# A relational graph layer: 240 of its 784 edge columns sorted by source tile on the chip, the rest gathered

**Profiler page.** The page is one execution under the profiler, slowest core; times in us unless marked ns, Lnnn a source line. Parts: engine busy times, 40 slices in busy tenths (PEclk is TensorE's granted clock), DMA queues, the critical chain, the costliest instruction groups (busy, mean ns, idle before and its releaser), DMA issues.

```text
span 3097.4 us, 65749 instructions
## 1 busy us (share of the span) xinstructions
PE 2030.3 (66%) x18482; PEld 1327.8 (43%) x18533; DVE 1909.1 (62%) x6966; ACT 799.1 (26%) x1562; POOL 1524.6 (49%) x1618
## 2 busy tenths in 40 slices
PE   4999988856111111111109999978888888888887
PEld 2222288555111111111109999974444444444444
DVE  7999965366555455555557666675555555555555
ACT  3777750232000000000000000014444444444442
POOL 4000000077777777777750000026777777777774
PEclk9999989865555555555559999979999999999998
DMA  1000000111111111111110000013333333333332
GB/s 29 0 0 0 0 3 4 67 20 21 20 20 19 20 19 20 20 20 19 20 13 2 2 2 2 2 28 51 52 53 52 52 52 53 52 53 52 53 52 35
DMA packets 201945, 81.65 MB, mean 26 GB/s; under 512 B 147816, under 2 KB 201432, under 8 KB 201824
## 3 DMA queue, kind: packets, MB, share of 16 engines
q0 software_dynamic: 50176, 38.64, 9.4%
q1 hardware_dynamic: 151648, 41.21, 6.6%
HBM read 73.17 MB, written 6.53 MB: 26 GB/s over the span
## 4 chain that ended last, share of the span: by engine, by line
POOL 35%; PE 31%; issue 24%; DVE 5%; DMA 2%; ACT 2%; POOLq 1%; DVEq 0%; SPq 0%; ACTq 0%
POOL scr L485 18%; POOL adj L497 17%; PE psum L589 13%; PE psum L536 7%; PE psum L543 3%; PE psum L584 2%; DMA scr<-msg_table,scr 2%; ACT adj L804 1%; PE psum L626 1%; PE psum L617 1%; PE psum L566 1%; PE psum L713 1%; PE psum L691 1%; DVE adj L934 1%; PE psum L723 0%
## 5 line engine op out<-in xcount | busy, mean ns | idle before, releaser
L485 POOL DMA_INDIRECT scr<-msg_table,scr x784 | 750.4, 957 | 798.9 <-issue 792.8
L497 POOL DMA_INDIRECT adj<-node_table,adj x784 | 742.0, 946 | 721.3 <-issue 706.2
L637 PE MATMUL psum<-scr 128*128 128x48 bf16 x2352 | 128.6, 215 | 784.8 <-DVEq L1140 784.8
L637 PEld LDWEIGHTS psum<-scr 128*128 128x128 bf16 x2352 | 103.2, 116 | 812.7 <-DVEq L1140 812.7
L589 PE MATMUL psum<-scr,adj 128*128 128x144 bf16 x6600 | 414.5, 226 | 0.0
L589 PEld LDWEIGHTS psum<-scr,adj 128*128 128x128 f16 x6600 | 412.9, 98 | 0.0
L1005 DVE TENSOR_SCALAR scr<-iota_code,scr 128x500 f16<-128x500 f16 x784 | 290.8, 484 | 1.0 <-DVE scr L997 1.0
L830 ACT COPY scr<-idx_msg 128x4 uint32 (+1 forms) x196 | 37.6, 193 | 904.3 <-PE psum L637 902.3
L795 ACT ACTIVATE adj<-psum 128x500 f32 x392 | 237.8, 607 | 103.7 <-PE psum L543 96.1
L1306 DVE CAST adj<-psum 128x192 bf16<-128x192 f32 x196 | 70.1, 358 | 300.8 <-PE psum L729 300.8
L536 PE MATMUL psum<-scr 128*128 128x500 f16 x784 | 235.5, 382 | 15.9 <-DVE scr L1007 9.5
(11 more groups left out here) (221 smaller groups left out, 2888.1 us busy)
## 6 DMA issues: line engine op xcount, KB each, us to landing
adj<-rel_rows SPq DMA_DIRECT2D x196, 128.0 KB
scr<-msg_table,scr POOLq DMA_INDIRECT x784, 2.4
adj<-node_table,adj POOLq DMA_INDIRECT x784
adj<-in_edge_attr_dram SPq DMA_DIRECT2D x390, 16.0 KB
msg_table<-scr SPq DMA_DIRECT2D x25, 192.0 KB, 1.8
node_table<-adj SPq DMA_DIRECT2D x1, 600.0 KB, 5.1
x<-in_x_dram SPq DMA_DIRECT2D x1, 576.0 KB
out_dram<-x SPq DMA_DIRECT2D x2, 288.0 KB
```

Of the source, the lines that this page charges most:

```text
L485: pool.indirect_dma_start(out=GM[:, k, t * D:(t + 1) * D], out_offset=None, in_=msg_table, in_offset=bass.IndirectOffsetOnAxis(ap=IDX[:, k ...
L497: pool.indirect_dma_start(out=G3[:, k, t, 0:D], out_offset=None, in_=node_table, in_offset=bass.IndirectOffsetOnAxis(ap=IDX3[:, k, t:t + 1 ...
L637: last = nc.tensor.matmul(psum[:, 4 + k % 2, 0:D], lhsT=OH1[:, k % 2, t, :], rhs=GP[:, k % 2, t, j, :], start=(t == 0 and j == 0), stop=(t ...
```

**Timings so far.**

| what | value |
|---|---|
| median of 3 executions | 3103.14 us (3101.51 to 3108.14) |
| the profiled execution's own time | 3099.24 us |
| its span in the profile | 3097.4 us |
| mean granted TensorE clock | 0.813 |
| TensorE (PE) busy | 2030.3 us, 66% |
| VectorE (DVE) busy | 1909.1 us, 62% |
| ScalarE (ACT) busy | 799.1 us, 26% |
| GpSimd (POOL) busy | 1524.6 us, 49% |
| gathers of layer 2 on GpSimd | 784, 957 ns each |
| gathers of layer 4 on GpSimd | 784, 946 ns each |

**Task.**

```python
h = jnp.maximum(_layernorm(x, axis=-1), 0.0)
h1 = jax.nn.relu(jnp.einsum('ni,rij->nrj', h, weight1) + bias1)   # 8 relations
h2 = jnp.einsum('nrj,rjo->nro', h1, weight2)
msg = h2[src, rel_type] * norm                                    # 100000 x 48
agg = jax.ops.segment_sum(msg, dst, num_segments=3125)
x = x + jax.nn.relu(agg + bias2)
```

**Modification.** The edges of the first 240 columns are sorted by the tile of their source node while the adjacency is built. GpSimd makes a mask for each of the 25 source tiles, TensorE counts and ranks by matmuls with a triangular matrix between its steps of the build, and ScalarE and GpSimd turn this into a slot for every edge. GpSimd then scatters one 8-byte record per edge (destination, relation and source row in one number, and the weight) with 240 indirect DMAs into a table of 272 columns in HBM, in which each source tile begins a new column. The table is read back, VectorE unpacks it during the feature matmuls of layer 2, and TensorE transposes it.

In layer 2 each of the 272 sorted columns loads the whole 128 x 384 block of its source tile with a plain DMA from SyncE. A transposed one-hot matmul picks a row of the block for every edge, ScalarE multiplies each of the 8 relations of that row by a mask that holds the weight, VectorE adds the 8 up, and TensorE sums by destination. The other 544 columns are gathered as before, two sorted columns beside each group of four. For these, the weight moves into the one-hot matrix, and TensorE multiplies in f32 instead of in three bf16 parts. The first 196 of the 392 steps of the build are written out instead of looped. The diff, cut to its core:

```diff
+SC = 240
+SH = SC // 2
+ST = SC + NT + 7
+SG = ST // 4
+UG = (NC - SC) // 4
+BODY = UG // 4
...
+HOOKED = 7
...
+            sp.wait_ge(s_srowout, 48)
+            sp.wait_ge(s_most1, 1)
+            most1 = sp.value_load(passes[0:1, 3:4], min_val=0, max_val=BLANK)
+            tables = msg_table.rearrange("(n e) f -> n (e f)", e=REL)
+            q_reg = [sp.alloc_register(f"sp_q{k}") for k in range(4)]
+            with sp.Fori(0, most1 // 2 + 1) as p:
+                with sp.Fori(0, SG) as i:
+                    n = sp.snap(p * SG + i)
+                    sp.wait_ge(s_goht, n + 1)
+                    sp.dma_start(RROW, src_rows[bass.ds(i * 4, 4), :].rearrange("a b -> (a b)").partition_broadcast(P)).then_inc(s_rb, 16)
+                    sp.load(q_reg, base_all[32:33, bass.ds(i * 4, 4)])
+                    for j in range(4):
+                        q = sp.snap(q_reg[j], min_val=0, max_val=NT - 1)
+                        sp.wait_ge(s_gg, sp.snap(n * 4) + (j + 1))
+                        sp.dma_start(TB[:, j % 2, :], tables[bass.ds(q * P, P), :]).then_inc(s_tb[j % 2], 16)
+            sp.wait_ge(s_l1done, 1)
+            sp.dma_start(rel_b[:, PADC:], rel_save).then_inc(s_relback, 16)
...
+            def buckets(j, done):
+                for e, b in enumerate(range(2 * j, min(NT, 2 * j + 2))):
+                    last = nc.gpsimd.tensor_scalar(BR[:, j % 2, e, :], q_c[:, 0:SC], float(b * QS), None, ALU.is_equal)
+                last.then_inc(done, 1)
+            for j in range(PAIRB):
+                if j >= 2:
+                    pool.wait_ge(s_bfree, j - 1)
+                buckets(j, s_bp)
...
+            def ranks(j):
+                w = min(NT, 2 * j + 2) - 2 * j
+                pool.wait_ge(s_rankc, j + 1)
+                L.do(nc.gpsimd.tensor_tensor(SEV[:, 0:w, :], SEV[:, 0:w, :], BR[:, j % 2, 0:w, :], ALU.mult))
+                L.do(nc.gpsimd.tensor_tensor(RANK[:, 0:w, :], RANK[:, 0:w, :], SEV[:, 0:w, :], ALU.add))
+                pool.sem_inc(s_rankfree, 1)
+            for j in range(PAIRB):
+                if j >= 2:
+                    pool.wait_ge(s_rank, j - 1)
+                buckets(j, s_bq)
+                if j:
+                    ranks(j - 1)
+            ranks(PAIRB - 1)
+            L.do(nc.gpsimd.tensor_tensor(RANK[:, 0, :], RANK[:, 0, :], RANK[:, 1, :], ALU.add))
+            L.do(nc.gpsimd.tensor_copy(idx_msg[:, PADC:ST], RANK[:, 0, :]))
+            pool.sem_inc(s_slots, 1)
+            for c0, c1, frec in FREC:
+                for c in range(c0, c1):
+                    pool.indirect_dma_start(out=rec_table, out_offset=bass.IndirectOffsetOnAxis(ap=idx_msg[:, PADC + c:PADC + c + 1], axis=0),
+                                            in_=frec[:, c - c0, :], in_offset=None).then_inc(s_scat, 16)
+            pool.wait_ge(s_scat, 16 * SC)
+            for k, (j0, j1) in enumerate(SROWS):
+                pool.dma_start(BACK[k][0:j1 - j0, :], rec_table[j0 * P:j1 * P, :].rearrange("(j s) f -> j (s f)", s=P)).then_inc(s_back, 16)
+            pool.wait_ge(s_srow, 1)
+            for k, (j0, j1) in enumerate(SROWS):
+                pool.dma_start(src_rows[j0:j1, :], SROW[0:j1 - j0, k, :]).then_inc(s_srowout, 16)
...
+            def gather(k, g):
+                pool.wait_ge(s_idx, g + (k + 1))
+                pool.wait_ge(s_seg, g + (k + 1))
+                pool.sem_inc(s_mark, 1)
+                for t in range(4):
+                    pool.indirect_dma_start(out=GM[:, k, t * D:(t + 1) * D], out_offset=None, in_=msg_table,
+                                            in_offset=bass.IndirectOffsetOnAxis(ap=IDX[:, k, t:t + 1], axis=0)).then_inc(s_gath[k], 16)
+            for k in range(4):
+                gather(k, 0)
...
+            def totals(j):
+                pe.wait_ge(s_bp, j + 1)
+                for e, b in enumerate(range(2 * j, min(NT, 2 * j + 2))):
+                    for h in range(2):
+                        last = nc.tensor.matmul(psum[0:SH, 0, h * NT + b:h * NT + b + 1], lhsT=BR[:, j % 2, e, h * SH:(h + 1) * SH], rhs=onesh[:, 0:1], start=True, stop=True)
+                last.then_inc(s_bfree, 1)
...
+            def rank(j):
+                pe.wait_ge(s_hilo, 2)
+                pe.wait_ge(s_bq, j + 1)
+                if j >= 2:
+                    pe.wait_ge(s_rankc, j - 1)
+                for e, b in enumerate(range(2 * j, min(NT, 2 * j + 2))):
+                    out = psum[:, 2 + j % 2, e * SC:(e + 1) * SC]
+                    pick = identh[0:NT, b:b + 1].broadcast_to((NT, P))
+                    nc.tensor.matmul(out, lhsT=TRI, rhs=BR[:, j % 2, e, :], start=True, stop=False)
+                    nc.tensor.matmul(out, lhsT=pick, rhs=HI, start=False, stop=False)
+                    last = nc.tensor.matmul(out, lhsT=pick, rhs=LO, start=False, stop=True)
+                last.then_inc(s_rank, 1)
+            def between(at):
+                if 28 <= at and (at - 28) % 4 == 0 and (at - 28) // 4 < PAIRB:
+                    totals((at - 28) // 4)
+                if at == 88:
+                    offsets()
+                if at == 98:
+                    starts()
+                if 112 <= at and (at - 112) % 6 == 0 and (at - 112) // 6 < PAIRB:
+                    rank((at - 112) // 6)
...
+            def segments(k, g, used):
+                pe.wait_ge(s_woh, g + 1)
+                pe.wait_ge(s_gath[k], used)
+                pe.wait_ge(s_acc, g + 2)
+                pe.sem_inc(s_mark, 1)
                 for t in range(4):
-                    for j in range(3):
-                        last = nc.tensor.matmul(psum[:, 4 + k % 2, 0:D], lhsT=OH1[:, k % 2, t, :],
-                                                rhs=GP[:, k % 2, t, j, :], start=(t == 0 and j == 0), stop=(t == 3 and j == 2))
+                    last = nc.tensor.matmul(psum[:, 4, 0:D], lhsT=OH1[:, k % 2, t, :],
+                                            rhs=GM[:, k, t * D:(t + 1) * D], start=(t == 0), stop=(t == 3))
                 last.then_inc(s_seg, 1)
-
-            for j in range(PEEL):
+            def tile_segment(u, e):
+                pe.wait_ge(s_gw, e + 3)
+                pe.wait_ge(s_gacc, e + (2 - u))
+                pe.sem_inc(s_mark, 1)
+                nc.tensor.matmul(psum[:, 5, 64 * u:64 * u + D], lhsT=OHD[:, u, :], rhs=WG[:, u, :], start=True, stop=True).then_inc(s_gseg, 1)
+            def tile_gather(t, n, e, used):
+                pe.wait_ge(s_goht, n + 2)
+                pe.wait_ge(s_tb[t % 2], used)
+                pe.wait_ge(s_gtmp, e + 1)
+                pe.sem_inc(s_mark, 1)
+                nc.tensor.matmul(psum[:, 6 + t % 2, 0:REL * D], lhsT=OHT1[:, t * P:(t + 1) * P], rhs=TB[:, t % 2, :], start=True, stop=True).then_inc(s_gg, 1)
+            def body1(b, first=False, extra=None):
+                at = (lambda v: v) if isinstance(b, int) else pe.snap
+                g, e, n, used, tused = at(b * 4), at(b * 8), at(b * 2), at(b * 64), at(b * 64)
+                for k in range(4):
+                    if extra:
+                        extra(b * 4 + k)
+                    if not (first and k == 0):
+                        segments((k - 1) % 4, g + (k - 1), used + (64 if k else 0))
+                    for u in range(2):
+                        tile_gather(2 * (k % 2) + u, n + k // 2, e + (2 * k + u), tused + (16 * k + 16))
+                    if not (first and k < 2):
+                        for u in range(2):
+                            tile_segment(u, e + (2 * k - 4 + u))
...
+                act.wait_ge(s_seg, g + 1)
+                nc.scalar.copy(IDX[:, k, :], idx_msg[:, cut(c, 4)]).then_inc(s_idx, 1)
+            def pick(u, t, s, n, e):
+                act.wait_ge(s_gg, e + 3)
+                act.wait_ge(s_gmask, n + 1)
+                act.wait_ge(s_gw, e + 1)
+                for r in range(REL):
+                    last = nc.scalar.activation(TMP1[:, u, r * D:(r + 1) * D], psum[:, 6 + u, r * D:(r + 1) * D], ACT.Copy, scale=MG[:, s, t, r:r + 1])
+                last.then_inc(s_gtmp, 1)
+            def body1(i, b, last=False, extra=None):
+                at = (lambda v: v) if isinstance(b, int) else act.snap
+                g, e, n = at(b * 4), at(b * 8), at(b * 2)
+                c = at(i * 16) if not isinstance(i, int) else i * 16
+                for k in range(4):
+                    if extra:
+                        extra(b * 4 + k)
+                    if not (last and k):
+                        stage1((k + 3) % 4, c + (ST + 4 * (k + 3)), g + (k + 3))
+                    for u in range(2):
+                        pick(u, 2 * (k % 2) + u, k // 2, n + k // 2, e + (2 * k + u))
...
+            def sorted_rows():
+                dve.wait_ge(s_back, 48)
+                for k, (j0, j1) in enumerate(SROWS):
+                    m = j1 - j0
+                    v, vi = BACK[k][0:m, 0:256:2], MINT[0:m, :].bitcast(I32)
+                    V.do(vec.tensor_scalar(MINT[0:m, :], v, 0.0, ROUND, ALU.is_lt, ALU.mult))
```

(207 more changed lines are left out.)

344 lines of the change are left out of this document (230 added, 114 removed).

**After the run.** New time over old: 1.3388, so slower.

The changed kernel takes 4155.73 us (median of 4; 4148.52 to 4159.72) beside 3102.32 us before: a ratio of 1.3388, 95% interval 1.3361 to 1.3414. The profiled execution took 4159.72 us, with a span of 4157.9 us and a mean granted clock of 0.777.

A forecast was written before the change was run, and what follows sets the result against it. GpSimd's gathers were taken to pace layer 2, with TensorE and VectorE filling the build: -302 us gathers, +75 work beside them, +35 build, +12 unpacking = -180 us, so 2923 us, between 2830 and 3035.

The forecast's parts named there:

- 544 gathers left: Layer 2: 544 of 784 gathers remain at 1.262 us each, 687 us, 302 us less.
- The charge for the work beside the gathers: Layer 2: two sorted tiles added beside each group of four gathers cost 0.55 us per group on average, 75 us.
- The half clock: Layer 2: TensorE's added matmuls take about 2.8 us per group, but up to 5.6 us at the half clock.
- The build, charged with 35 us: Build: some 125 small TensorE matmuls and about 100 GpSimd operations beside busy TensorE and VectorE cost 35 us.
- Unpacking, charged with 12 us: Before the gathers: VectorE's unpacking of the sorted columns costs some 12 us.
- The scatters: GpSimd's 240 scatters take 303 us, from near 230 to near 535 us, ahead of the first gather at 611 us.
- The rival that was named, 3159 us: Strongest way to a slower kernel: longer build, late scatters and slow lockstep give 3159 us; slower had chance 0.11.
- slow lockstep of 6.5 us: Slower case, layer 2: lockstep takes 6.5 us per group, 884 us, saving only 104 us.
- build grown by 60 us: Slower case, build: VectorE's work holds up GpSimd, so the build grows by 60 us.
- 100 us lost to late scatters: Slower case, before layer 2's gathers: the scatters end 100 us too late.
- gathers that fall away: Layer 2: fewer gathers, 544 left of 784, save 302 us.

**Why the prediction was wrong.**

The forecast was 2923 us (2830 to 3035); measured were 4155.73 us.

- **Main cause: "544 gathers left" was false, because layer 2 is walked through twice.** The number of walks is a value that the kernel computes from its data, and the change made it depend on the sorted columns too. One column of 272, which holds edges of the last source tile (53 nodes instead of 128), spreads over destinations 161 to 272 and so over three windows of 64 instead of two, and that makes all 34 loop bodies with all gathers, loads and picks run again. With the count taken from the gathered columns alone the kernel took 3156.6 us, some 1000 us less; with only that one column left out of the count it took 3151.7 us. The prediction read the gathers that one walk holds off the diff, and never asked which data the number of walks comes from.
- **The charge for the work beside the gathers, 0.55 us per group or 75 us, was the second failure.** One walk's gathers took 973.6 us and not 687 + 75 = 762 us: the charge measures 973.6 - 687 = 287 us. The prediction did say that ScalarE, TensorE and VectorE wait for each other in order, but it priced each engine by itself (3.3 us, 2.8 to 5.6 us) against GpSimd's 5.05 us per group. What sets the pace is a ring in which TensorE and VectorE take turns, and there the times add up: 1.71 + 2.69 + 0.60 us on TensorE and 1.81 + 0.34 us on VectorE make 7.15 us, while no engine is busy over 70%. With nothing changed but the place of two steps within the order (tile matmuls ahead of block matmuls, the addition ahead of the messages), one walk took 2870.8 us instead of 3156.6 us, and 5.21 us per group instead of 7.17 us; a group whose matmuls all ran at the lower clock took 5.25 us instead of 7.15 us, so the order does it without the clock's rise.
- **The half clock was seen and its size was about right.** The granted clock in layer 2 was 0.56, close to the lower of the two levels (1.2 and 2.4 GHz), and TensorE's 5.0 us of the ring are near the 5.6 us that the prediction gave as its upper bound. The charge should have gone on from there, because VectorE's 2.15 us come on top.
- **The build, charged with 35 us, took 40 us more**: ScalarE's last write of the adjacency starts at 429.3 instead of 389.5 us. **Unpacking, charged with 12 us,** came out at its size: the first gather came 51.1 us later, 39.8 us from the build and 11.3 us in the stretch after it, where VectorE unpacks.
- **The scatters were placed too early, but it cost nothing visible.** They ran from 263.0 to 617.7 us and not from 230 to 535 us. VectorE came to the unpacking at 633 us, after the table had been asked back at 620.6 us, and did not stand idle for it.
- **The rival that was named, 3159 us, is close to the kernel with one walk (3156.6 us), but not for its reason**: it counted on a slow lockstep of 6.5 us (measured 7.17 us), on a build grown by 60 us (measured 40 us), and also on 100 us lost to late scatters: they ended 83 us later than forecast, and the stretch between the build and the first gather grew by 11.3 us only. That the two times agree is luck.

For one walk, with the count taken from the gathered columns alone, the terms read -302 + 287 + 50 + 14 = 49 us in the spans (3147.3 against 3097.4 us), where the forecast had -302 + 75 + 35 + 12 = -180 us: gathers that fall away, work beside the rest, the later first gather, and what comes after the last gather, which the forecast left out.

With one walk and the ring opened the forecast of 2923 us would have been too high by 52 us (2870.8 us, with 23 of the 30720 sorted edges left out of the sums), but the kernel that was timed is not that one.

**What to carry to other kernels.**

Where a loop's trip count is a maximum over data, find the worst group of the new arrangement, ragged last tile included, before costing one trip: a single outlier repeats the work of everyone. When work is added beside a stage that one engine paces, don't compare each engine's sum with the pace; follow the order of waits from one group to the next and add up whatever lies in a ring, above all through a buffer that exists only once. Here the sign of the ring was a stage in which no engine was busy over 70% while the old pacemaker idled, and moving one step in each of two engines' programs opened it.

**What the runs showed of the hardware that was not expected.**

VectorE stops beside GpSimd's operations on two tiles, hardly slows beside its masks, and not at all beside its scatters. These are 100 us of the build of the kernel before, then stretches of the changed kernel's build with GpSimd's masks (first row), with masks and rank sums, in which it multiplies ranks by a mask and adds them up (second row), and with scatters (third row):

```profile
150.00:250.00 100.00, 97.61 (x357) 25.53 (x357) 100.00 (x477) 72.00 (x119) 0.00 (x0) 1.00 0.00 0
```

```profile
100.00:130.00 30.00, 26.50 (x125) 9.32 (x125) 30.00 (x128) 19.44 (x32) 27.27 (x20) 1.00 0.00 1
150.00:250.00 100.00, 82.15 (x323) 23.69 (x321) 96.32 (x333) 55.58 (x100) 80.55 (x54) 0.97 0.00 1
300.00:400.00 100.00, 97.63 (x357) 25.50 (x357) 100.00 (x476) 71.80 (x120) 81.71 (x61) 1.00 0.02 1
```

In 100 us VectorE did 477 instructions before, 427 (128 in 30 us) beside masks and a few other operations, 333 beside masks and rank sums, and 476 beside as much GpSimd time in scatters. The timeline of the changed kernel shows which operations of GpSimd cost it:

```profile
183.84 0.59 DVE L1376 TENSOR_SCALAR scr<-iota_all,scr 128x500 f16<-128x500 f16 x2
...
184.32 1.10 POOL L641 TENSOR_TENSOR x<-x 128x480 f32<-128x480 f32 x1 [0.45 <-ACT x L1118]
184.36 1.27 DVE L1378 TENSOR_SCALAR scr<-iota,scr 128x128 f16<-128x128 f16 x2
...
185.50 1.74 POOL L642 TENSOR_TENSOR scr<-scr,x 128x480 f32<-128x480 f32 x1
185.55 0.60 DVE L1376 TENSOR_SCALAR scr<-iota_all,scr 128x500 f16<-128x500 f16 x2
...
186.07 1.38 DVE L1378 TENSOR_SCALAR scr<-iota,scr 128x128 f16<-128x128 f16 x2
...
187.37 0.60 DVE L1376 TENSOR_SCALAR scr<-iota_all,scr 128x500 f16<-128x500 f16 x2
187.43 3.65 POOL L603 TENSOR_SCALAR x<-scr 128x240 f16<-128x240 f32 x2 [0.20 <-POOL scr L642]
...
187.89 0.56 DVE L1378 TENSOR_SCALAR scr<-iota,scr 128x128 f16<-128x128 f16 x2
```

A pair of VectorE's 128x128 one-hots took 0.56 us beside a mask (L603), but 1.27 and 1.38 us beside the multiplication and the addition of two tiles (L641, L642), and each time it ended 0.2 us after GpSimd did. From 183.84 to 187.37 us VectorE did 8 instructions in 3.53 us, where 477 in 100 us would be 1.68 us. With 13 such pairs, the last of them half as wide, that is up to 24 us of the 40 us that the build lost, an estimate; what the rest consists of is not shown. The Trainium skill, page "SBUF — State Buffer", section "SBUF: two separate sides", says that VectorE in some modes and GpSimd share a port pair that one of them holds for a whole instruction while the other waits. The two-tile operations agree with that (1.27 us beside 1.10 us); the masks do not show such a wait (0.56 us), and no run here shows in which mode VectorE's instructions ran.

The same section warns that a DMA that GpSimd issues can starve for descriptors while VectorE holds the pair. Here a scatter became 44% longer, no more: 1382 ns (median) while the build kept VectorE busy all the time and 959 ns after it, from the same source tile, and VectorE lost nothing (476 against 477). Whether the scatters waited for descriptors, no run here shows. First all scatters of the changed kernel, then two windows (duration in ns min/median/max, first and last start):

```profile
L657 POOL DMA_INDIRECT rec_table<-rel_b,idx_msg x136: 954/1381/1803, 263.0 to 479.6; - x136
L657 POOL DMA_INDIRECT rec_table<-scr,idx_msg x104: 954/959/2170, 480.9 to 617.7; - x104
```

```profile
L657 POOL DMA_INDIRECT rec_table<-rel_b,idx_msg x61: 1375/1382/1388, 298.6 to 399.8; - x61
L657 POOL DMA_INDIRECT rec_table<-rel_b,idx_msg x29: 954/959/1649, 434.8 to 473.7; - x29
```

The granted clock differed between kernels that do the same work in another order. In layer 2 it was 0.56 in the changed kernel and 0.73 with the two steps moved; with half of the columns left out of the block matmul, in the old order, it was 0.50, the lower of the two levels. There a 48-column record of the sums took 414 ns on average instead of 387 ns in one walk with all columns: cutting TensorE's work took away part of its own gain.
